# Delta recurrence of layer 2: from single steps to pairs of steps, with the key products read back from memory

## The chip, the cores and the metric

The kernel runs on the 8 NeuronCores of one Trainium2 chip, the same program on each, in one launch. A core has TensorE (matrix products into PSUM), VectorE, ScalarE and GpSimd (element-wise work on 128 partitions), SyncE (SP here), which only issues transfers, and 16 DMA engines. The metric is the device time of the slowest core in microseconds.

## The reference, cut to what matters

The program is a network of four layers; only the attention part of layer 2 is touched. It is a delta rule over a batch of 8 sequences of 512 steps, one sequence per core, with 16 heads of dimension 8. Query q and key k are normalised to length 1. For each sequence and head, with an 8x8 state that starts at zero:

```
v_old  = k_t . state
delta  = clip(v_t - v_old, -1, 1)
state += clip(0.9 * k_t (outer) delta, -1, 1)
m      = max |state| ; if m > 10: state *= 0.9
o_t    = clip(state . q_t, -1, 1)
```

A core works through the S = 512 steps of its sequence, with head and value index on the 128 partitions (head h, value lane e at partition 8h+e). Since the key has length 1, the inner clip of the update never binds, and since the cap of 10 is hardly ever reached, the kernel first computes all deltas without it and repeats the recurrence slowly (delta_with_shrinking, L1720) only if a state went over 9.99 times. Then the delta of step t is clip(v_t + sum over s < t of c(s,t) delta_s), with c(s,t) = -0.9 k_s . k_t for the head of the partition. These key products can be made ahead; the chain of clips can't.

Beside the recurrence runs the feed-forward part of the same layer: E = 8 experts, each an up matmul to 512 with GELU and a down matmul to 128, weighted by a router and summed into g. Its work fills TensorE and ScalarE and isn't part of the chain.

## The kernel before

Layer 2 runs four stages that concern us, each closed by a barrier of all engines: delta_project (L1412), delta_and_experts (L1494), delta_with_shrinking (a test of one number) and delta_output (L1803).

delta_project computes k, q and v by three matmuls (L1438), evicts them on ScalarE (L1457), squares k and q (L1461), sums the squares per head by a matmul (L1442), takes the root (L1464), and VectorE clamps, inverts (L1485) and multiplies (L1487), for k and then q. Eight matmuls (L1449) spread the key's 8 dimensions over the lanes of a head; ScalarE and VectorE copy the results to keys (L1467, L1490). GpSimd makes the spreading matrix (L1430) and clears gather (L1432). ScalarE also writes -v into r (L1459).

delta_and_experts cuts the 512 steps into 32 chunks of 16. For each chunk GpSimd multiplies 16 keys by the 32 keys of this and the next chunk (L1632, 512 elements per partition), TensorE sums this over the head's lanes times -0.9 (L1653), ScalarE copies it into a ring of 6 chunks, gram (L1692). VectorE then does, per step: clip r of the step into delta (L1589); at most one filler; a two-element scan (L1603) that adds this delta's share to the next step's r; an update of r of all later steps in the 32-step window (L1610). The instructions wait through one semaphore on the result they need, the wide update being off the chain for all but the step after next. Fillers serve the chunk before: one product key times delta (L1549), eight scans of 16 elements that add up the states (L1554, one per key dimension), one maximum (L1556), and the base of the chunk after next: two products of the keys with the last state (L1568) and two sums (L1573), added to r by L1598. So what a chunk two or more away adds comes through the states on VectorE.

The order on the other engines is written out by hand, expert by expert: TensorE four up matmuls (L1667), four chunks' gram matmuls, sixteen down matmuls of the expert before (L1678); ScalarE the GELUs (L1705), the gram copies and the weighting (L1715); GpSimd the outer products and one addition to g per expert (L1644). At the end VectorE finishes the last chunk's states, reduces the peaks (L1621), TensorE transposes them (L1684) and VectorE writes the flag (L1625). SP issues nothing in this stage.

delta_output multiplies states by q (L1815, two of eight on GpSimd), sums by matmuls (L1843) and projects.

## Time and profile before

| | |
|---|---|
| median of three runs | 951.15 us (950.74 to 951.57) |
| profiled execution, its own time | 951.9 us |
| its span, first to last instruction, slowest core (core 2) | 950.1 us |
| spans of the eight cores | 943.9 to 950.1 us |
| VectorE busy in the span | 625.7 us (66%) |
| TensorE busy | 662.0 us (70%) |
| ScalarE busy | 338.3 us (36%) |
| GpSimd busy | 150.4 us (16%) |

The span is the time between the first and the last instruction of one core. The time of an execution contains it and a little around it. Busy shares are means over the four layers, which have different limits; the stage of the change is cut out below. TensorE's granted clock is given as a part of 2.4 GHz: 1.00 is 2.4 GHz and 0.50 is 1.2 GHz, the only two levels; a value between is a mean over a stretch. A matmul of fp32 operands stands in the trace as two records, each with a weight load.

### The profile page before, as it was taken

The numbers are of one execution on the slowest core, as the hardware profiler recorded it, in microseconds if no ns is written. First come the engines' busy times: TensorE is split into PE (matmuls) and PEld (weight loads), VectorE is DVE, ScalarE is ACT, GpSimd is POOL, SyncE is SP. The second block draws the span as 40 slices with busy tenths as digits, with TensorE's granted clock in tenths as the row PEclk, the third lists the DMA queues.
The fourth block names the chain that finished last, engine by engine and source line by source line (L and its number), as shares of the span: only waits on it lengthen the run. The fifth ranks groups of instructions, "written<-read, shape, count | busy, mean of one in ns | idle before, by whom it ended". The sixth has DMA issues, their size and how long they took to land. (4 is left out here: it accounts for less than half of the span.)

```text
span 950.1 us, 13615 instructions; the slowest of 8 cores (943.9 to 950.1 us)
## 1 busy us (share of the span) xinstructions
PE 662.0 (70%) x3962; PEld 389.6 (41%) x3962; DVE 625.7 (66%) x3098; ACT 338.3 (36%) x787; POOL 150.4 (16%) x229
## 2 busy tenths in 40 slices
PE   1599799999589996257353545365044899995996
PEld 0344346666355665112131323144012556653564
DVE  4866256665446783347999999999963557631643
ACT  2245356554445563124102211122002446663221
POOL 0100024443213331104102201211012100000000
PEclk9999799999785999559666775778566859995999
DMA  4320575000200000320000000000002510000000
GB/s 122 73 65 0 85 140 177 1 2 1 53 1 1 1 2 7 110 69 1 1 1 1 0 1 1 1 0 1 1 6 72 151 50 2 1 1 1 1 1 11
DMA packets 32042, 28.90 MB, mean 30 GB/s; under 512 B 6704, under 2 KB 27600, under 8 KB 31840
## 3 DMA queue, kind: packets, MB, share of 16 engines
q1 hardware_dynamic: 31968, 28.03, 12.2%
q8 instruction: 32, 0.52, 0.2%
q14 instruction: 42, 0.34, 0.1%
HBM read 27.72 MB, written 5.55 MB: 35 GB/s over the span
## 5 line engine op out<-in xcount | busy, mean ns | idle before, releaser
L1610 DVE SCALAR_TENSOR_TENSOR l_steps<-d_gram,l_steps 128x30 f32<-128x30 f32 (+3 forms) x510 | 129.0, 253 | 0.0
L1653 PE MATMUL ps<-d_outer,d_minus_beta 128*128 128x512 f32 (+1 forms) x64 | 52.8, 947 | 105.8 <-ACT d_gram L1692 66.5
L889 POOL TENSOR_SCALAR a_probs<-a_probs,a_rinv 128x512 f32<-128x512 f32 (+3 forms) x128 | 76.6, 612 | 147.5 <-DVE a_rinv L1075 147.5
L1603 DVE TENSOR_TENSOR_SCAN l_steps<-d_gram,l_steps 128x2 f32<-128x2 f32 x511 | 84.1, 165 | 1.8
L1692 ACT ACTIVATE d_gram<-ps 128x512 f32<-128x512 f32 (+1 forms) x32 | 18.9, 591 | 175.6 <-DVE l_steps L1610 168.9
L1589 DVE TENSOR_SCALAR l_steps<-l_steps 128x1 f32<-128x1 f32 x512 | 74.0, 144 | 2.1 <-ACT d_gram L1692 1.9
L1653 PEld LDWEIGHTS ps<-d_outer,d_minus_beta 128*128 128x128 f32 x64 | 15.0, 276 | 139.1 <-issue 88.6
L931 PE MATMUL ps<-a_KT,a_QT 64*128 64x512 f32 (+3 forms) x256 | 69.0, 598 | 2.5 <-ACT a_probs L1002 1.0
L1554 DVE TENSOR_TENSOR_SCAN l_states<-d_one,l_states,d_change 128x16 f32<-128x16 f32 x248 | 69.6, 281 | 0.3
L1062 DVE TENSOR_REDUCE a_top<-ps 128x1 f32<-128x512 f32 x64 | 41.4, 686 | 36.9 <-PE ps L931 36.9
L942 PE MATMUL ps<-ident,a_probs 128*128 128x128 f32 x416 | 62.0, 289 | 4.5 <-ACT a_PT L1015 3.2
L942 PEld LDWEIGHTS ps<-ident,a_probs 128*128 128x128 f32 x416 | 45.6, 144 | 44.0 <-POOL a_probs L889 38.5
L955 PE MATMUL ps<-a_PT,a_V 128*64 128x128 f32 x832 | 61.8, 287 | 0.0
L1002 ACT ACTIVATE a_probs<-ps,a_top 128x512 f32<-128x512 f32 x64 | 43.4, 683 | 41.0 <-DVE a_top L1062 41.0
L2379 ACT ACTIVATE a_PT<-ps 128x512 f32<-128x512 f32 (+1 forms) x96 | 45.4, 527 | 34.8 <-PE ps L2223 22.6
L955 PEld LDWEIGHTS ps<-a_PT,a_V 128*64 128x64 f32 x832 | 45.3, 140 | 11.9 <-issue 11.8
L1002 ACT ACTIVATE a_probs<-a_biased,a_top 128x128 f32<-128x128 f32 (+3 forms) x64 | 35.4, 554 | 34.3 <-DVE a_top L1057 34.2
L1057 DVE CUSTOM_DVE_ANT_0 a_biased<-ps,bias,a_null_s 128x128 f32<-128x128 f32 (+3 forms) x64 | 32.7, 548 | 20.5 <-PE ps L931 20.3
L1632 POOL TENSOR_TENSOR d_outer<-l_key 128x512 f32<-128x512 f32 (+1 forms) x32 | 33.0, 1042 | 58.4 <-PE ps L1653 35.5
L1090 DVE COPY a_PT<-ps 128x512 f32<-128x512 f32 (+3 forms) x64 | 37.1, 580 | 6.8 <-PE ps L942 6.8
L1678 PEld LDWEIGHTS ps<-l_w,d_hT 128*128 128x128 f32 x256 | 38.4, 236 | 7.5 <-issue 5.6
L1678 PE MATMUL ps<-l_w,d_hT 128*128 128x128 f32 x256 | 37.7, 318 | 1.5 <-ACT d_hT L1705 1.5
(391 smaller groups left out, 1345.3 us busy)
## 6 DMA issues: line engine op xcount, KB each, us to landing
copies<-table SPq DMA_DIRECT2D x1, 5120.0 KB, 34.8
bias<-copies SPq DMA_DIRECT2D x4, 1024.0 KB, 12.8
l_w<-in_L_ffn_W_dram SPq DMA_DIRECT2D x16, 256.0 KB, 5.9
bias<-in_all_latents_dram SPq DMA_DIRECT2D x8, 256.0 KB, 5.2
l_wg<-in_L_ffn_wg_dram SPq DMA_DIRECT2D x8, 192.0 KB, 5.1
l_wu<-in_L_ffn_wu_dram SPq DMA_DIRECT2D x8, 192.0 KB, 4.9
l_wd<-in_L_ffn_wd_dram SPq DMA_DIRECT2D x8, 192.0 KB, 5.1
a_wq<-in_L_attn_Wq_dram SPq DMA_DIRECT2D x2, 512.0 KB, 4.4
```

The lines of the kernel that those rows point to most:

```text
L889: nc.gpsimd.tensor_scalar(probs[:, n % PROBS, 0:width], probs[:, n % PROBS, 0:width], rinv[:, n:n + 1], 1.0, ALU.mult, ALU.mult).then_inc( ...
L931: nc.tensor.matmul(c.ps[n % S_BANKS][:, 0:a.keys(m) * P], queries, keys, start=True, stop=True).then_inc(scored, 1)
L942: last = nc.tensor.transpose(c.ps[T_BANK + side][:, k * P:(k + 1) * P], probs[:, n % PROBS, k * P:(k + 1) * P], c.ident[:])
L955: last = nc.tensor.matmul(c.ps[O_BANK + group % 2][DH * side:DH * (side + 1), (m % GROUP) * P:(m % GROUP + 1) * P], a.values(w, m, side, k ...
L1002: nc.scalar.activation(probs[:, n % PROBS, 0:width], src, ACT.Exp, bias=top[:, n:n + 1], scale=-1.0 if a.bias is not None else 1.0, accum_ ...
L1554: pieces.append(lambda d=d, start=start: nc.vector.tensor_tensor_scan(k.states[:, j, d, :], one[:], change[:, d, :], start, ALU.mult, ALU. ...
L1589: chain.mark(nc.vector.tensor_scalar(share, k.r[:, t:t + 1], -CLAMP, CLAMP, ALU.max, ALU.min))
L1603: chain.mark(nc.vector.tensor_tensor_scan(pair(S + t + 1, S), row[:, s:s + 2], pair(t, 2 * S + 1), 0.0, ALU.mult, ALU.add))
L1610: last = nc.vector.scalar_tensor_tensor(out=k.r[:, rest], in0=row[:, s + 2:n], scalar=share, in1=k.r[:, rest], op0=ALU.mult, op1=ALU.add)
L1653: nc.tensor.matmul(c.ps[gram_banks[j % 2]][:, 0:CHUNK * width(j)], minus_beta[:], outer[:, j % 2, :, 0:width(j)], start=True, stop=True).t ...
L1678: last = nc.tensor.matmul(c.ps[4 + d % 2][:, q * P:(q + 1) * P], hT[:, d % 2, f, q * P:(q + 1) * P], k.w2[:, d, f, :], start=f == 0, stop= ...
L2379: nc.scalar.activation(PT[:, late % 2, hl, part_at[part]:part_at[part] + widths[part]], c.ps[exp_banks[n % 3]][:, 0:widths[part]], ACT.Exp ...
```

## The change

The recurrence goes two steps at a time. CHUNK stays 16; PAIR = 8 is the number of pairs in a chunk, COUPLES = 256 the number of all pairs. A pair (a, b) of steps is one "source" and one "target". For each target there is a line of 3 groups of SLOTS = 29 elements in terms and in bounds. Two slots in each group belong to each source that is still felt directly, at most WIDE - 1 = 13 pairs back; the slots of the base and of the cut follow. One scan instruction with the operations subtract and min runs over the three groups of one target, from the first slot in use to the end: 61 + 2n elements, where n is the number from sources(t), 6 to 13 in the steady state. It yields the negated first delta and the second delta of the pair in two places of results.

Per pair p VectorE issues: the scan of p; the products of pair p-1 with its key products for the targets from p+1 on (share over later, 6 elements per target, up to 12 targets, in two instructions where the ring of 64 targets wraps); a wait for the scan; the product of pair p for target p+1 alone (6 elements); at the third pair of each chunk the product of the state sum in PSUM with the head mask (128 elements), else at most one filler; a wait for the product. Fillers now work on groups of 64 steps: for each of 8 key dimensions a product, a scan and a maximum of 64 elements, 24 per group, of which the last group's stand behind the loop in 12 pairs (mark, then link with a wait). There are waits at a chunk's start (kept, gram_copied or gram_loaded), at its third pair (gathered, based) and at its seventh (base_copied).

The base of later targets goes through TensorE: ScalarE copies a chunk's deltas into delta (two small copies, kept), TensorE turns them (matmul with the identity), ScalarE copies the turned block (tcopied), TensorE adds its product with the turned keys to the state sum (gathered), VectorE masks it (masked), TensorE multiplies it with key3 onto start3 (based), and ScalarE copies 24 elements into the base slots (base_copied).

The key products of chunks 0 and 1 are made as before, in four halves of 8 steps x 42 columns (336 elements) by GpSimd, TensorE and ScalarE. All others are made block by block (a block is 128 steps, 8 chunks): eight fills of two matmuls with 32 rows and 210 columns each, from keys masked per head (own_key, four copies of 512 elements on ScalarE) and key3, then a copy of 420 elements into block_gram by ScalarE. SP writes each block to the new DRAM tensor grams in eight transfers (16 partitions x 16 heads x 42 floats, so pieces of 168 bytes), waits for all, and loads each chunk back with one transfer into a ring of 4 (128 partitions x 672 floats = 344 KB, every head's block read eight times). Block 0's fills stand ahead of the experts' work; the fills of block b+1 stand in the third to sixth chunk of block b, two per chunk.

The experts' work is spread over the chunks: two ups in each of chunks 0 to 4 and one in each of chunks 5 to 26, two downs (each four matmuls of 128 columns) in each of chunks 3 to 5 and one in each later chunk. A down's weighted result is added in PSUM by a matmul with the identity (add_up), and VectorE adds the sum to g once, at the end. GpSimd has nothing in the loop.

delta_project gains: memsets on GpSimd of bounds (1914 elements), terms (6090 elements) and 30 small ones, on VectorE the pair products, key3, start3, size, first bases, minus_beta and two memsets; on TensorE one matmul of 256 columns and four transposes of k; on ScalarE two copies of the turned keys. The order becomes k, v, q, and q's normalisation comes behind the key's new work.

states is now [P, DN, S] in memory instead of chunk by chunk; delta_output and slow_step are adapted to it.

The diff, cut to its core:

```diff
-                    dve.wait_ge(gram_copied, j + 1)
-                    for s in range(CHUNK):
-                        chain.mark(nc.vector.tensor_scalar(share, k.r[:, t:t + 1], -CLAMP, CLAMP, ALU.max, ALU.min))
-                        if s < len(fillers):
-                            chain.mark(fillers[s]())
-                        dve.wait_ge(dve_done, clipped)
-                            chain.mark(nc.vector.tensor_tensor_scan(
-                                pair(S + t + 1, S), row[:, s:s + 2], pair(t, 2 * S + 1), 0.0, ALU.mult, ALU.add))
-                            last = nc.vector.scalar_tensor_tensor(
-                                out=k.r[:, rest], in0=row[:, s + 2:n], scalar=share, in1=k.r[:, rest], op0=ALU.mult,
-                                op1=ALU.add)
...
+                def scan_of(p):
+                    at = BASE - 2 * sources(p) - 1
+                    return nc.vector.tensor_tensor_scan(
+                        line(results, p % (2 * PAIR)), line(terms, term_at(p)), line(bounds, bound_at(p)), 0.0,
+                        ALU.subtract, ALU.min)
+                def share(p, first, n):
+                    to = bass.AP(tensor=terms[:].tensor,
+                                 offset=terms[:].offset + term_at(first) * 3 * SLOTS + BASE - 2 * (first - p),
+                                 ap=[[(LAG + TERM_RING) * 3 * SLOTS, P], [1, 2], [3 * SLOTS - 2, n], [SLOTS, 3]])
+                    return nc.vector.tensor_tensor(
+                        to, coefs, both(p).unsqueeze(2).unsqueeze(3).broadcast_to([P, 2, n, 3]), ALU.mult)
...
+                        scan_at = chain.n
+                        if p > 0:
+                            parts = later(p - 1)
+                            for part in parts:
+                                    chain.mark(share(p - 1, *part))
+                            dve.wait_ge(dve_done, scan_at)
+                        if p + 1 < COUPLES:
+                            chain.mark(share(p, p + 1, 1))
+                        ready = chain.n
+                        if i == 2 and m >= 1:
+                            dve.wait_ge(gathered, m)
+                            nc.vector.tensor_tensor(gathered_state[:], c.ps[state_bank][:, 0:P], k.same_head[:],
+                                                    ALU.mult).then_inc(masked, 1)
+                        elif group >= 0 and not (i == 0 and m % PER_GROUP == 0):
+                                chain.mark(filler(group, n_filler))
+                        dve.wait_ge(dve_done, ready)
...
+                    if i == 0 or m == EARLY:
+                        sp.wait_ge(gram_copied, fill_number(b, fills))
+                        for w in range(b * PER_BLOCK, (b + 1) * PER_BLOCK):
+                            sp.dma_start(
+                                bass.AP(tensor=c.grams.tensor, offset=c.grams.offset + w * H * CHUNK * wide,
+                                        ap=[[wide, CHUNK], [CHUNK * wide, H], [1, wide]]),
+                                block_gram[CHUNK * at:CHUNK * (at + 1), :, 3 * PAIR * at:3 * PAIR * at + wide]
+                            ).then_inc(written, 16)
+                        sp.wait_ge(written, 16 * PER_BLOCK * (b + 1))
+                    if m >= RING:
+                        sp.wait_ge(batch_done, m - RING + 1)
+                    sp.dma_start(gram[:, m % RING].rearrange("p s t -> p (s t)"), ...
...
+                for m in range(CHUNKS):
+                    if m >= 1:
+                        pe.wait_ge(kept, m)
+                        nc.tensor.matmul(c.ps[turn_bank][rows_of(m - 1), 0:P], k.delta[:, two_chunks(m - 1)], c.ident[:],
+                                         start=True, stop=True).then_inc(turned, 1)
+                        for n in downs_of(m - 1):
+                            add_up(n)
+                        if m >= 2:
+                            pe.wait_ge(masked, m - 1)
+                            nc.tensor.matmul(c.ps[state_bank][:, 0:P], c.ident[:], gathered_state[:], start=True, stop=False)
+                        pe.wait_ge(tcopied, m)
+                        nc.tensor.matmul(c.ps[state_bank][:, 0:P], k.turned_key[rows, (m - 1) % 2, b * P:(b + 1) * P],
+                                         turned_delta[rows, :], start=m == 1, stop=True).then_inc(gathered, 1)
+                    for x, n in enumerate(downs_of(m)):
...
+                    for n in ups_of(m):
...
+                    for b, n in fills_of(m):
+                        fill(b, n)
```

## Rows read from the trace of the kernel before

**Rows 1.** The page, its head.
```profile
span 950.1 us, 13615 instructions; the slowest of 8 cores (943.9 to 950.1 us)
```

**Rows 2.** Windows of the stage: stretch, length, busy (records) per engine, clock, DMA.
```profile
core 2: us, PE busy (x) PEld busy (x) DVE busy (x) ACT busy (x) POOL busy (x), PEclk, DMA share, GB/s
433.80:436.80 3.00, 1.83 (x4) 0.59 (x4) 1.13 (x2) 0.60 (x1) 2.66 (x3) 1.00 0.02 5
436.80:694.30 257.50, 115.46 (x381) 64.54 (x380) 254.51 (x1993) 46.59 (x96) 40.20 (x38) 0.69 0.00 1
694.30:698.50 4.20, 0.37 (x1) 0.08 (x1) 3.20 (x14) 0.00 (x0) 0.00 (x0) 0.50 0.00 0
```

**Rows 3.** The page's costliest groups: busy us, mean ns, idle before.
```profile
L1610 DVE SCALAR_TENSOR_TENSOR l_steps<-d_gram,l_steps 128x30 f32<-128x30 f32 (+3 forms) x510 | 129.0, 253 | 0.0
L1603 DVE TENSOR_TENSOR_SCAN l_steps<-d_gram,l_steps 128x2 f32<-128x2 f32 x511 | 84.1, 165 | 1.8
```

**Rows 4.** Timeline of VectorE, one undisturbed step: start us, length us, instruction.
```profile
514.89 0.14 DVE L1589 TENSOR_SCALAR l_steps<-l_steps 128x1 f32<-128x1 f32 x1
514.96 0.24 DVE L1554 TENSOR_TENSOR_SCAN l_states<-d_one,l_states,d_change 128x16 f32<-128x16 f32 x1
515.11 0.14 DVE L1603 TENSOR_TENSOR_SCAN l_steps<-d_gram,l_steps 128x2 f32<-128x2 f32 x1
515.17 0.23 DVE L1610 SCALAR_TENSOR_TENSOR l_steps<-d_gram,l_steps 128x26 f32<-128x26 f32 x1
515.33 0.14 DVE L1589 TENSOR_SCALAR l_steps<-l_steps 128x1 f32<-128x1 f32 x1
```

**Rows 5.** Timeline where GpSimd multiplies: VectorE's wide update, GpSimd's products.
```profile
438.48 2.11 POOL L1632 TENSOR_TENSOR d_outer<-l_key 128x512 f32<-128x512 f32 x2 [0.26 <-PE ps L1653]
439.53 1.10 DVE L1610 SCALAR_TENSOR_TENSOR l_steps<-d_gram,l_steps 128x28 f32<-128x28 f32 x1
```

**Rows 6.** Timeline of VectorE in the last chunk, a step without a filler.
```profile
693.00 0.15 DVE L1589 TENSOR_SCALAR l_steps<-l_steps 128x1 f32<-128x1 f32 x1
693.18 0.16 DVE L1603 TENSOR_TENSOR_SCAN l_steps<-d_gram,l_steps 128x2 f32<-128x2 f32 x1
```

**Rows 7.** Single lines of VectorE: minimum, median and maximum ns, first and last start.
```profile
L1603 DVE TENSOR_TENSOR_SCAN l_steps<-d_gram,l_steps x511: 129/146/1006, 437.0 to 694.0; 128x2 f32<-128x2 f32 x171
L1554 DVE TENSOR_TENSOR_SCAN l_states<-d_one,d_change x8: 173/180/182, 449.5 to 453.3; 128x16 f32<-128x16 f32 x8
L1568 DVE TENSOR_TENSOR d_given<-l_keys,l_states x60: 202/211/1000, 454.2 to 685.5; 128x64 f32<-128x64 f32 x60
L1549 DVE TENSOR_TENSOR d_change<-l_keys,l_steps x32: 279/282/1359, 449.0 to 694.4; 128x128 f32<-128x128 f32 x32
```

**Rows 8.** TensorE at both clocks (windows), up matmuls, and a small matmul with its reader.
```profile
620.00:624.00 4.00, 4.00 (x16) 3.20 (x15) 4.00 (x38) 0.00 (x0) 0.00 (x0) 0.50 0.00 0
652.00:656.00 4.00, 2.94 (x26) 2.94 (x27) 4.00 (x31) 2.04 (x6) 1.31 (x2) 1.00 0.00 0
...
626.66 3.60 PE L1667 MATMUL ps<-xnT,l_w 128*128 128x512 f32 x8
...
396.20 0.40 PE L1324 MATMUL ps<-ident,l_weight 128*32 128x128 f32 x1 [3.54 <-DVE l_weight L1367]
396.64 0.27 ACT L1341 ACTIVATE r_weightT<-ps 32x128 f32<-32x128 f32 x1 [2.85 <-PE ps L1324]
```

**Rows 9.** DMA: issues with KB and us to landing; ns of SP's own issue.
```profile
x<-in_L_attn_latents_dram SPq DMA_DIRECT2D x1, 256.0 KB, 3.4
table<-pb_minus SPq DMA_DIRECT2D x1, 40.0 KB, 1.8
...
L1311 SPq DMA_DIRECT2D l_w<-in_L_ffn_W_dram x16: 357/596/2949, 392.9 to 406.5; - x16
```

**Rows 10.** The projection stage: timeline of two instructions, and one group of GpSimd.
```profile
418.99 3.35 DVE L1485 RECIPROCAL p_length<-p_length 128x512 f32<-128x512 f32 x1
423.17 7.41 PE L1449 MATMUL ps<-l_key,l_spread 128*128 128x512 f32 x12 [4.14 <-DVE l_key L1487]
...
L1432 POOL MEMSET l_gather<- 128x1024 f32 x1 | 1.0, 951 | 0.0
```

More of the change, by code:

```diff
@@ L1409, in __init__, with couples @@
         self.over = sb("over", [1, 1], I32)
+def couples(t):
+    return t.rearrange("p (n two) -> p n two", two=2)
 def delta_project(nc, c, k):
@@ L1491, in delta_project @@
+                chain.wait()
         st.end()
```

578 lines of the change are left out of this document (389 added, 189 removed).

## Prediction

> **What bounds the kernel now.** The time to explain is that of the profiled execution, 951.9 us around a span of 950.1 [rows 1]; the median of three runs is 951.15, so my sum is made against 951.9 and I take 0.75 off at the end. I cut the span by the stage that the change rewrites [rows 2]: 3.0 us until VectorE starts its first step, 257.5 us of recurrence, 4.2 us of tail. In the 257.5 VectorE is busy 254.5, TensorE 115.5, ScalarE 46.6, GpSimd 40.2 and the DMA engines nothing. Two of VectorE's three instructions per time step are the dearest groups there [rows 3]. So the order of VectorE's instructions sets the end, and everything else has room.
>
> The timeline shows one step undisturbed [rows 4]: clip at 514.89, a filler at 514.96, the two-element scan at 515.11, the wide update at 515.17, next clip at 515.33. A step is 0.44 us; 512 make 225. The other 32 us come where GpSimd multiplies: the wide update, 0.23 us in rows 4, takes 1.10 while two outer products run on GpSimd [rows 5]. With GpSimd out of the loop this goes.
>
> Rows 4 give two more things. A 16-element scan (0.24) holds the next instruction back only 0.15, so an independent successor starts 0.08 before its predecessor's recorded end. A dependent one starts 0.03 after it (0.15 at 693.00, successor at 693.18 [rows 6]).
>
> **The new step: 256 pairs.** A pair is a scan over all sources, the products of the pair before for later targets, the product for the next pair, and a filler. The chain is scan, own product, next scan.
> - Scan: a line of 61+2n elements with n from 6 to 13, mean 80. Two elements take 0.146, sixteen without a pointer 0.180 [rows 7]: 2.4 ns an element, so 0.146+78x0.0024 = 0.335. From below, 1.1 ns (the slope of a product) gives 0.23; from above the extremes of the two rows (129 and 182) give 3.8 ns and 0.44.
> - Later products: 6(12-i) elements for the i-th pair of a chunk, mean 51, by 1.1 ns (0.211 at 64 elements, 0.282 at 128 [rows 7]) 0.197; they lie under the scan's latency, 0.255+0.115 = 0.37 against 0.365.
> - Own product, 6 elements: 0.211-58x0.0011 = 0.15. Its access patterns have four dimensions and no row has such a one; 0.15 from below, 0.21 from above (64 plain elements).
> - Sum: 0.335+0.03+0.15+0.03 = 0.545, with 0.02 for the later products standing in the way 0.565.
>
> A filler (64-element product or maximum) ends in the shadow of the own product. A 64-element scan does not: 0.24+48x0.0024 = 0.355, which delays the next pair by 0.15; 7 groups x 8 are in the loop, 8.4 us. The 31 masking products (128 elements from PSUM) cost some 0.13 more than a short filler, 4 us. Thus 256x0.565+8.4+4 = 157 us.
>
> On the scan's slope the Trainium skill (DVE: opcode table, instruction layouts, handler registers and perf-mode slots, section 6) says that tensor_tensor_scan runs at half throughput, which speaks against putting 80 elements where 2 were. At 0.96 GHz (VectorE: DVE Perf Modes, Specifications) that is an estimate of 2.08 ns an element; the rows show 2.4. By the page the loop would be 6 us shorter than my sum.
>
> **What is added to the loop.** (a) Start. VectorE needs the first two half products; GpSimd 336 elements, TensorE, ScalarE as before: 3 us, no change. But chunk 2 needs its key products through memory. ScalarE makes four masked copies and four half copies (4.9 us from stage start), TensorE eight fills of 420 columns (0.9x420/512 = 0.75 each at the full clock [rows 8]), done at 11. SP then issues eight writes at 0.5 (0.36 to 0.6 in the issue row [rows 9]) and waits 2 for the last (1.8 for the nearest write, 40 KB): 17. The load of 344 KB takes 4 (256 KB in 3.4 [rows 9]): 21. Chunks 0 and 1 are 9.1 us of VectorE work from 3.0; 9 us are lost. Inside this, chunk 1 also waits for its base, as TensorE starts the loop only after the fills; this is part of the same 9.
> (b) TensorE per chunk. At the full clock a 128-column fp32 matmul takes 2.94/13 = 0.23, at half clock 4.00/8 = 0.5; an up matmul 3.60/4 = 0.9 and (by its columns) 1.7 [rows 8]. A plain chunk has four of 128 columns (turn, add, identity, gather), four down, two small, one up: 3.3 us at full, 6.2 at half clock, against 4.95 of VectorE. VectorE waits at its third pair for the gather, some 1.65 into the chunk, and at its seventh for the bases, at 4.1. From the last scan: two small ScalarE copies, matmul (0.44 to its reader), copy 0.27 [rows 8], add, identity, gather: 1.4 into the chunk at full clock, no stall; 2.3 at half clock.
> (c) Chunks with fills (12). Each adds two fills in one bank, 0.75+0.55+0.75 = 2.05 full, 3.4 half. At full clock +0.4 for each of the eight in blocks 1 and 2, and +7.6 in chunks 2 to 5, where two downs and two ups coincide: 11. At half clock 62. Which clock? TensorE full at 1.2 GHz for 4 us was at 2.4 afterwards, and 73% busy it stayed at 2.4 [rows 8]; the plain chunk asks 67%. I take one fifth at half: 16 us. The other chunks by the same fifth 4, and 1.0 for each of the last five, without ups and so likely at 1.2 GHz: 9.
> (d) Blocks 1 to 3: fills end in the block's sixth chunk, write and load need 10 us, two chunks are 10: 1 us each, 3.
> Loop: 157+9+16+9+3 = 194, against 257.5: -63.5.
>
> **Outside the loop.** Tail: the last 24 fillers are now 12 pairs with a wait behind each, 4x(0.38+0.67+0.38) = 5.7, where one product, eight scans and a maximum stood; with the sum out of PSUM (0.7) +3.2 in all. Projection stage: a q normalisation (reciprocal 3.35 [rows 10]) moves behind the key's new work, some dozen instructions of 0.2 to 0.35; spreading (7.41 for twelve of sixteen records [rows 10]) starts behind one more matmul and four transposes. GpSimd's memsets of 1914 and 6090 elements (0.95 per 1024 [rows 10]) last until 418 and hold VectorE's fast modes off as in rows 5, its 30 small ones end at 423, before VectorE asks at 426. The key is ready no earlier than now; +2.5 (0 to +5). The output stage reads the same 512 elements per lane: 0. GpSimd's eight additions go to TensorE (b).
>
> 951.9-63.5+3.2+2.5 = 894.1; less 0.75: **893 us**.
>
> **Rivals.**
> A. TensorE's clock is low half of the time, and the gather is what VectorE waits for: (c) 36, other chunks 15, loop 220, **920**. For it: the clock was 0.69 in the loop [rows 2], and a chain of small matmuls is no dense work. Against: the old work came in bursts with pauses, the new is spread.
> B. Pairs are cheaper: scans at the lower bound and clock full: 256x0.50, waits 9+11+4, loop 165, **865**. For it: 1.1 ns on products. Against: the scan rows.
> C. The products come late from memory: eight writes of 256 pieces of 168 B. No row shows such a write; 16-partition pieces cost SP up to 1 us each and the landing up to 6: +8 in each of four blocks, **926**. Beside it: the Trainium skill (DMA: Bandwidth & Descriptors, Specifications) says that under 512 B a transfer turns into read-modify-write; no run shows its price here.
> D. Slower: TensorE at 1.2 GHz all through becomes the bound. Plain chunks 6.2, fill chunks 9.5 and more: 157+9+62+20+5+3 = 256; with 5.7 outside **957**. It decides from a clock of 0.55 in the loop. Against: such a TensorE would be full, and full it rose to 2.4 GHz [rows 8].
> Not a rival but the width of the forecast: four-dimensional patterns that add 0.05 to 0.1 a pair give 906 to 919.
>
> **Chances.** Forecast 0.58, A 0.17, B 0.1, C 0.1, D 0.05. The forecast's own range is 878 to 908; A, B and C stretch it to 865 to 930. A measurement tells 0.2% (1.9 us) from no change: faster 0.94, same 0.01, slower 0.05.
>
> **What would show it.** The pair's period: 0.56 with a short filler, 0.71 with a scan. The scan of 80 elements at 0.33. VectorE's idle before the first chunk-2 scan and at the third pairs, which should be large only in chunks 1 to 6. A granted clock over 0.85 in the loop. Landing of the products within 4 us, writes within 6. The projection stage longer by 0 to 5. I am wrong if the pair is over 0.65, if VectorE idles over 60 us in the loop, or if the stage's gain is given back elsewhere.

## The result, and the profile after

The changed kernel takes 965.49 us (median of four runs, 961.09 to 988.41) against 951.36 for the kernel before beside it: a ratio of 1.0139, 95% interval 1.0115 to 1.0164. Ratios with an interval leave out executions in which the cores of one die show a lower clock than the others, so they are not quite the quotient of the medians. The kernel is slower, by less than 2% but beyond the interval; forecast were 893 us. The profiled execution took 961.09 us around a span of 959.3 us on core 6, 9.2 us more than the 951.9 against which the sum was made. The page of the changed kernel, with the groups that answer to [rows 1, 3] (busy us, mean ns, idle before and what ended it):

```profile
span 959.3 us, 13880 instructions; the slowest of 8 cores (929.8 to 959.3 us)
...
L1723 DVE TENSOR_TENSOR_SCAN d_results<-l_terms,l_bounds 128x81 f32<-128x81 f32 (+9 forms) x256 | 80.6, 315 | 40.2 <-ACT l_terms L1995 22.5
...
L1735 DVE TENSOR_TENSOR l_terms<-d_gram,d_results 128x6 f32<-128x6 f32 (+11 forms) x521 | 74.1, 195 | 0.0
...
L1862 PE MATMUL ps<-l_key,d_own_key 32*128 32x210 f32 x128 | 36.4, 448 | 8.2 <-ACT d_block_gram L1953 7.6
L1995 ACT ACTIVATE l_terms<-ps 128x24 f32<-128x24 f32 (+1 forms) x31 | 6.6, 213 | 93.5 <-PE ps L1920 93.5
L1805 DVE TENSOR_TENSOR d_gathered_state<-ps,l_same_head 128x128 f32<-128x128 f32 x31 | 9.0, 291 | 58.5 <-PE ps L1900 58.3
...
d_gram<-grams SPq DMA_DIRECT2D x30, 336.0 KB, 3.7
```

The spans of the eight cores now lie between 929.8 and 959.3 us; before they lay between 943.9 and 950.1. VectorE's work did shrink. The windows of core 6 (columns as in [rows 2]) show the whole loop, then a chunk with fills at 1.2 GHz, and a chunk without at 2.4 GHz:

```profile
core 6: us, PE busy (x) PEld busy (x) DVE busy (x) ACT busy (x) POOL busy (x), PEclk, DMA share, GB/s
436.15:699.30 263.15, 216.85 (x823) 147.91 (x822) 155.29 (x976) 76.79 (x257) 0.07 (x1) 0.68 0.20 45
...
633.80:645.90 12.10, 10.67 (x31) 6.99 (x30) 5.14 (x34) 3.21 (x11) 0.00 (x0) 0.50 0.21 29
651.60:656.90 5.30, 3.86 (x22) 2.59 (x22) 5.07 (x35) 1.91 (x8) 0.00 (x0) 1.00 0.25 78
```

VectorE's busy time in the loop fell from 254.5 us [rows 2] to 155.3, close to the forecast's 157, yet the loop grew from 257.5 to 263.2. TensorE went from 115.5 to 216.9 us busy. VectorE is idle for 108 us. The waits of core 6 say on whom (us in total, times, longest); the first line is ScalarE's own wait for the base, the others are VectorE's:

```profile
ACT l_terms L1995 <- PE ps L1920: 93.5, 30, 6.3
DVE d_gathered_state L1805 <- PE ps L1900: 58.3, 21, 6.7
...
DVE d_results L1723 <- ACT l_terms L1995: 22.5, 21, 2.8
...
DVE d_results L1723 <- DMA d_gram<-grams: 13.8, 3, 7.3
```

L1900 is the gather, L1920 the base: VectorE waits for TensorE's chain at two places (L1805, and L1723 through ScalarE's copy) and for memory at one. To see where they fall I took the starts of the first scan of every chunk as its borders. The fills of a chunk m weigh on VectorE's chunk m+1. On core 6:

| chunks | forecast, us | measured, us |
|---|---|---|
| 0 and 1 | 9.1 + 9 | 20.0 |
| 12 behind fills (3 to 6, 11 to 14, 19 to 22) | 59 + 16 | 133.3 |
| 7, 15, 23, ahead of a new block | 15 + 3 | 21.5 |
| the other 15 | 74 + 9 | 88.3 |

The loss stands in one row: the chunks behind fills last 11.1 us on average. A plain one lasts 4.67 to 5.35 us at the full clock. The timeline shows what is in such a chunk, here on core 2 (start, length, engine, line; in brackets the idle time before it and what ended it):

```profile
546.65 0.29 DVE L1723 TENSOR_TENSOR_SCAN d_results<-l_terms,l_bounds 128x75 f32<-128x75 f32 x1
...
547.17 0.97 PE L1862 MATMUL ps<-l_key,d_own_key 32*128 32x210 f32 x4
...
548.18 0.52 ACT L1953 ACTIVATE d_block_gram<-ps 128x420 f32<-128x420 f32 x1 [2.08 <-PE ps L1862]
...
548.75 0.97 PE L1862 MATMUL ps<-l_key,d_own_key 32*128 32x210 f32 x4 [0.61 <-ACT d_block_gram L1953]
549.76 0.52 ACT L1953 ACTIVATE d_block_gram<-ps 128x420 f32<-128x420 f32 x1 [1.06 <-PE ps L1862]
550.18 0.31 ACT L1970 ACTIVATE l_delta<-d_results 128x8 f32<-128x8 f32 x2
...
550.54 0.63 PE L1891 MATMUL ps<-ident,l_delta 128*32 128x128 f32 x2 [0.82 <-ACT l_delta L1970]
551.11 0.80 PE L1883 MATMUL ps<-d_weighted,ident 128*128 128x128 f32 x2
...
551.70 0.64 PE L1897 MATMUL ps<-d_gathered_state,ident 128*128 128x128 f32 x2
...
552.26 0.79 PE L1900 MATMUL ps<-d_turned_delta,l_turned_key 32*128 32x128 f32 x2
...
552.98 2.08 PE L1908 MATMUL ps<-l_w,d_hT 128*128 128x128 f32 x8
553.09 0.29 DVE L1805 TENSOR_TENSOR d_gathered_state<-ps,l_same_head 128x128 f32<-128x128 f32 x1 [4.14 <-PE ps L1900]
```

Read it from below. VectorE's third pair stands 4.14 us for the gather. The gather stands at the end of a chain that begins with ScalarE's copies of the deltas (L1970). The scan they need, the last of its chunk, ended at 546.94. But ahead of them in ScalarE's queue stand the copies of the two fills, with the second fill's matmuls between, until 550.18. From the end of the delta copies TensorE's chain runs almost wholly at 1.2 GHz: 2.6 us to VectorE's start.

### The profile page after: what moved, and what is told of

Its sections match the earlier page's. It is cut to its first block and busy times, and to the rows that moved or that the text cites. A ratio compares the mean times of both kernels' runs of the same rounds, so it can differ in the third digit from the quotient of the medians.

```text
span 959.3 us, 13880 instructions; the slowest of 8 cores (929.8 to 959.3 us)
## 1 busy us (share of the span) xinstructions
PE 765.2 (80%) x4412; PEld 475.3 (50%) x4412; DVE 540.2 (56%) x2114; ACT 371.2 (39%) x953; POOL 119.0 (12%) x225
## 5 line engine op out<-in xcount | busy, mean ns | idle before, releaser
L1723 DVE TENSOR_TENSOR_SCAN d_results<-l_terms,l_bounds 128x81 f32<-128x81 f32 (+9 forms) x256 | 80.6, 315 | 40.2 <-ACT l_terms L1995 22.5
L1735 DVE TENSOR_TENSOR l_terms<-d_gram,d_results 128x6 f32<-128x6 f32 (+11 forms) x521 | 74.1, 195 | 0.0
L1908 PE MATMUL ps<-l_w,d_hT 128*128 128x128 f32 x256 | 56.2, 392 | 0.0
L1927 PE MATMUL ps<-xnT,l_w 128*128 128x512 f32 x64 | 50.0, 888 | 1.6 <-ACT d_hT L1991 0.8
L1908 PEld LDWEIGHTS ps<-l_w,d_hT 128*128 128x128 f32 x256 | 48.7, 285 | 5.2 <-issue 2.7
L1862 PE MATMUL ps<-l_key,d_own_key 32*128 32x210 f32 x128 | 36.4, 448 | 8.2 <-ACT d_block_gram L1953 7.6
L1995 ACT ACTIVATE l_terms<-ps 128x24 f32<-128x24 f32 (+1 forms) x31 | 6.6, 213 | 93.5 <-PE ps L1920 93.5
L1805 DVE TENSOR_TENSOR d_gathered_state<-ps,l_same_head 128x128 f32<-128x128 f32 x31 | 9.0, 291 | 58.5 <-PE ps L1900 58.3
L1862 PEld LDWEIGHTS ps<-l_key,d_own_key 32*128 32x128 f32 x128 | 24.6, 234 | 29.6 <-issue 14.7
L353 PE MATMUL ps<-ident,xn 128*128 128x128 f32 x16 | 5.3, 434 | 40.0 <-ACT xn L373 40.0
```

The source lines that it names most:

```text
L1723: return nc.vector.tensor_tensor_scan(line(results, p % (2 * PAIR)), line(terms, term_at(p)), line(bounds, bound_at(p)), 0.0, ALU.subtract ...
L1735: return nc.vector.tensor_tensor(to, coefs, both(p).unsqueeze(2).unsqueeze(3).broadcast_to([P, 2, n, 3]), ALU.mult)
L1862: last = nc.tensor.matmul(bank_of(number)[:, x * cols:(x + 1) * cols], own_key[rows, 2 * (n // 4) + x, b * P:(b + 1) * P], k.key3[rows, b ...
L1908: last = nc.tensor.matmul(c.ps[down_bank][:, x * P:(x + 1) * P], hT[:, e % 2, f, q * P:(q + 1) * P], k.w2[:, e, f, :], start=f == 0, stop= ...
L1927: nc.tensor.matmul(c.ps[n % 2][:], k.w1[:, e, f * P:(f + 1) * P], c.xnT[:, 0, :], start=True, stop=True).then_inc(up_done, 1)
```

## The experiments

The experiments ran on three other chips: runs 1 to 4, runs 5 to 8, and runs 9 to 12. There the kernel before takes 975.5, 979.7 and 978.8 us, so each run is read as a ratio to the kernel before beside it; a figure in parentheses behind a ratio is its 95% interval, and runs 1 to 3 have none (their ratios are quotients of the medians). The times in us in the texts put down before runs 1 to 4 were reckoned from the first chip. "Loop" is from the first scan of chunk 0 to the last of chunk 31, smallest and largest of the eight cores in the profiled execution.

**1. No fills in the loop.** The fills of blocks 1 to 3 and their writes are left out; every block loads block 0's products again.

```diff
-            return [(b + 1, n) for n in (2 * (i - 2), 2 * (i - 2) + 1)] if b + 1 < blocks and 2 <= i <= 5 else []
+            return []
...
-                    if i == 0 or m == EARLY:
+                    if m == EARLY:
...
-                                 bass.AP(tensor=c.grams.tensor, offset=c.grams.offset + m * H * CHUNK * wide,
+                                 bass.AP(tensor=c.grams.tensor, offset=c.grams.offset + (m % PER_BLOCK) * H * CHUNK * wide,
```

> The kernel after, with the 24 fills of blocks 1 to 3 left out (their matmuls, ScalarE's copies and the eight writes per block); the loads stay 30 and read block 0's products again, so the deltas of later chunks are not the true ones. Theory F (the fills make VectorE wait: chunks 11 to 14 and 19 to 22 last 7.6 to 12.5 us where neighbours without fills last 4.8 to 5.1 on core 2): the twelve fill chunks fall to 5 to 6.9, the loop from 238 to 263 to about 190 to 220, the time from 965 to about 905 to 930, and the granted clock of the loop rises above 0.8. Rival G (the round trip of the base through ScalarE, TensorE and VectorE is too long in any chunk with experts' work): the fill chunks stay above 8 us and the time above 945.

Measured: 901.77 us (897.66 to 901.86), 0.924 of 975.5; loop 178.2 to 183.2 us. The forecast's sum without its terms for these fills and their memory is a loop of 194-16-3 = 175, so pairs, loads, bases on TensorE and the spread experts work nearly as forecast. All of the loss and more comes with the fills of the later blocks and their writes, which this run leaves out together.

**2. The fills on 128 rows.** Each fill's matmuls read all rows instead of the 32 of their head group, so the later blocks' products are wrong sums. Columns, count and order of instructions are unchanged.

```diff
-                    rows = slice(32 * (n % 4), 32 * (n % 4 + 1))
+                    rows = slice(0, P)
```

> The kernel after, with each fill matmul reading 128 rows instead of 32 (same columns, same number of instructions; the sums run over four times the heads, so the products are other numbers). Theory C (matmuls on 32 rows are what leaves the clock at 1.2 GHz while TensorE is busy all the time): the granted clock in chunks 11 to 14 and 19 to 22 rises from 0.50 to 0.70 to over 0.9, these chunks fall from 7.6 to 12.5 us to about 7, the loop to about 215, the time to about 930. Rival H (the rows do not matter, the pauses of TensorE behind ScalarE's copies do): clock and time stay as in the kernel after, 960 to 970.

Measured: 965.6 us (953.98 to 1009.16), 0.990; loop 233.2 to 242.7. Chunks 11 to 14 and 19 to 22 now stand at a granted clock of 1.00 and last 6.6 to 7.3 us, except chunk 11 on cores 0 and 7 (0.96 and 0.86, 8.3 and 8.7 us). Chunk 12 of core 2, first in the changed kernel, then here:

```profile
537.00:547.20 10.20, 8.77 (x32) 5.99 (x31) 5.10 (x33) 2.88 (x9) 0.00 (x0) 0.67 0.11 35
...
557.90:565.00 7.10, 5.54 (x30) 3.98 (x30) 4.97 (x32) 3.00 (x10) 0.00 (x0) 1.00 0.16 51
```

The order of instructions, and with it TensorE's pauses behind ScalarE's copies, is the same, so the clock fell in the changed kernel by the rows and not by the pauses. The clock and the chunks came as theory C had them, but not the time: chunks 7, 15 and 23 became 8.0 to 14.5 us, with 3.3 to 9.9 us of waiting for a load at the end. VectorE now reaches the block's border before the memory does.

**3. No experts.** Ups, downs, GELUs, weighting and sums are left out.

```diff
         def ups_of(m):
+            return range(0)
...
         def downs_of(m):
-            if m < 3:
-                return range(0)
+            return range(0)
...
-                dve.wait_ge(added, downs)
-                nc.vector.tensor_tensor(c.g[:], c.g[:], c.ps[sum_bank][:].rearrange("p (q d) -> p q d", d=D),
-                                        ALU.add).then_inc(marked, 1)
```

> The kernel after, with the experts' ups, downs, GELUs, weightings and additions left out of the loop, all else in place. Theory F: fill chunks lose 3 to 4 us of TensorE work at half clock (2.1 for the down, 1.9 for the up) and fall to about 6 to 8; chunks 3 to 6 to 6; plain chunks 5.0; the loop about 200, the time 905 to 925, though the clock is at 0.50 nearly all the time. Rival G: the base's round trip alone is longer than a chunk and the time stays above 940.

Measured: 953.28 us (two executions, 950.76 and 955.8), 0.977; loop 221.6 to 234.8, where 200 were expected: chunk 1 lasts 14.4 to 20.4 us and chunks 7, 15 and 23 last 8.0 to 13.1, again with waits for a load. From chunk 2 on the clock is 0.50, and still the chunks behind fills last only 7.6 to 8.4 us and plain ones 5.1 to 5.6. So the low clock by itself costs a plain chunk some 0.5 us; dear is the low clock together with fills and experts on TensorE, where a chunk's matmuls no longer fit.

**4. The order of ScalarE.** The first fill goes ahead of the ups on TensorE, and the copy of the second goes behind the next chunk's delta copies and its turned block.

```diff
+                    for b, n in fills_of(m)[:1]:
+                        fill(b, n)
                     for n in ups_of(m):
...
-                    for b, n in fills_of(m):
+                    for b, n in fills_of(m)[1:]:
                         fill(b, n)
...
+                        for b, n in fills_of(m - 1)[1:]:
+                            copy_fill(b, n)
                         for n in ups_of(m - 1):
                             e, f = divmod(n, f_tiles)
                             act.wait_ge(up_done, n + 1)
...
-                    for b, n in fills_of(m):
+                    for b, n in fills_of(m)[:1]:
                         copy_fill(b, n)
```

> The kernel after, same instructions, other order: TensorE makes the first fill of a chunk ahead of the up matmuls, and ScalarE copies the second fill only in the next chunk, behind the copies of the deltas and of the turned block. Theory O (half of what a fill chunk loses is order: ScalarE cannot copy the deltas before the second fill is copied, and TensorE pauses 0.6 us between the fills): each of the twelve fill chunks is 1.5 to 2.5 us shorter, the time about 940 to 950. Rival H' (TensorE at 1.2 GHz is full and only its work counts): at most 0.6 us per fill chunk, the time 957 to 965.

Measured: 971.1 us (954.34 to 1005.09), 0.985 (0.969 to 1.000); loop 210.0 to 241.1. In blocks 2 and 3 the chunks behind fills (11 to 14, 19 to 22) last 5.4 to 6.1 us where the clock is full, 10.0 to 11.0 where it is at 1.2 GHz against 11.5 to 12.5 in the changed kernel, and chunks 7, 15, 23 up to 15. So each such chunk is shorter by about what theory O had, and the time is not: by the interval it is not clear of the kernel before.

**5. The changed kernel beside the later runs.**

> The changed kernel itself, beside the reordered ones on one chip. If the chip of the runs so far is only slower as a whole (kernel before 975.5 there against 951.4), the changed kernel should stand at 1.014 of the kernel before again, about 985 to 990 us, and the reordered one (0.985 of before) would have gained 2 to 3%. If the reordering gained nothing and that chip merely treats the two kernels differently, the changed kernel comes out near 970 here and the order of ScalarE explains nothing of the loss.

Measured: 986.8 us (981.07 to 1011.43), 1.0087 (1.0045 to 1.0128); loop 240.0 to 261.6. The ratio is a little nearer to 1 than on the first chip, the sign is the same. Between the two ratios, 1.009 and 0.985, the reordering of run 4 is worth some 2.4%, with some 1.6% to either side.

**6. Order, and the fills a chunk earlier.**

```diff
-            return [(b + 1, n) for n in (2 * (i - 2), 2 * (i - 2) + 1)] if b + 1 < blocks and 2 <= i <= 5 else []
+            return [(b + 1, n) for n in (2 * (i - 1), 2 * (i - 1) + 1)] if b + 1 < blocks and 1 <= i <= 4 else []
```

> The reordered kernel (first fill ahead of the ups, the second fill's copy behind the next chunk's correction copies) with each block's fills one chunk earlier (second to fifth chunk of a block instead of third to sixth). Theory of late memory: the eight writes and the load go out a chunk (5 to 6 us) sooner, the waits at the starts of chunks 8, 16 and 24 (3 to 11 us each with the reordering) fall to 0 to 4 us, and chunks 7, 15 and 23 (7.5 to 15 us) to 5 to 8: 12 to 20 us off the reordered kernel, about 0.965 of the kernel before. Rival, the clock alone: the waits moved with the clock, the time stays within 5 us of the reordered kernel and the slow chunks are the fill chunks at the lower clock.

Measured: 966.4 us (956.18 to 970.2), 0.985 (0.976 to 0.993); loop 193.6 to 244.0. The waits went as the theory of late memory said (at the starts of chunks 8, 16 and 24 at most 1.9 us on any core), but the time is the rival's: the slowest core gained nothing. On cores 0, 1, 3, 4 and 7 the clock stood at 1.2 GHz in chunks 10 to 13 and 18 to 21, on cores 2 and 6 in chunks 10 to 13 only. On core 5 the same program kept 2.4 GHz there and had a loop of 193.6. The windows of the two cores in block 2's fills show a TensorE without a gap at either level:

```profile
core 4: us, PE busy (x) PEld busy (x) DVE busy (x) ACT busy (x) POOL busy (x), PEclk, DMA share, GB/s
537.60:579.70 42.10, 42.10 (x119) 27.51 (x118) 19.86 (x126) 11.08 (x38) 0.00 (x0) 0.50 0.14 33
558.60:569.20 10.60, 10.60 (x31) 7.06 (x30) 4.97 (x31) 2.77 (x9) 0.00 (x0) 0.50 0.09 32
...
core 5: us, PE busy (x) PEld busy (x) DVE busy (x) ACT busy (x) POOL busy (x), PEclk, DMA share, GB/s
540.00:550.00 10.00, 10.00 (x52) 6.65 (x50) 8.96 (x59) 4.43 (x16) 0.00 (x0) 1.00 0.17 61
```

Core 4 had waited 0.6 us at chunk 8 for its load and fell to 1.2 GHz in chunk 9, ahead of the fills; core 5 had not waited and had not fallen. But core 2 had not waited either and fell in the same chunk, so a wait is not what every fall needs. In blocks 2 and 3 of this kernel the chunks with fills of 32 rows then kept the level at which they were entered. That is no rule for all such chunks: in block 1 (chunks 3 and 4), where two ups and later two downs of a chunk stand beside the fills, the clock rose to 1.00 on every core, and in the changed kernel it went up and down inside them.

**7. All three.** As the run before this, with the fills on 128 rows (again wrong sums).

> The kernel of the run before this one with the fill matmuls over all 128 rows instead of 32; the later blocks' products are then wrong sums, the time is what is read. Theory of the clock: the granted clock stays at 1.00 in the chunks with fills on every core, each of them 5.3 to 6.1 us, the eight cores' spans draw together (within 15 us instead of 25 to 57), and with the memory early enough the slowest core ends 10 to 25 us ahead of the same kernel on 32 rows, about 0.945 of the kernel before. Rival: the rows do nothing once the order is mended (its fill chunks were at 5.35 to 6.1 us on most cores): within 5 us of the kernel on 32 rows.

Measured: 925.95 us (924.03 to 932.58), 0.945 (0.940 to 0.951); loop 196.5 to 200.2 on all cores. The ratio is the one that the clock theory named, the gain over run 6 (40 us) is more than its 10 to 25. The same chunk of core 4 in both kernels, TensorE's timeline; first 32 rows:

```profile
560.79 1.76 PE L1862 MATMUL ps<-l_key,d_own_key 32*128 32x210 f32 x4
...
564.92 2.08 PE L1908 MATMUL ps<-l_w,d_hT 128*128 128x128 f32 x8
```

and 128 rows, with the window of the chunk:

```profile
546.50:551.80 5.30, 5.30 (x32) 4.03 (x31) 4.83 (x31) 2.84 (x10) 0.00 (x0) 1.00 0.20 65
...
548.46 1.16 PE L1908 MATMUL ps<-l_w,d_hT 128*128 128x128 f32 x8
...
549.82 0.96 PE L1862 MATMUL ps<-l_key,d_own_key 128*128 128x210 f32 x4
```

The instructions are the same, only the rows of the fills differ. With 32 rows core 4 stays at 1.2 GHz from 537.6 to 579.7 us; with 128 it too fell in chunk 9 (0.59), and was back at 1.00 in chunk 11. A small part of the gain isn't the clock: where both kernels stood at 1.00, chunks 10 to 13 of core 5 took 5.5 to 5.8 us with 32 rows and 5.1 to 5.4 with 128. That is 0.4 us a chunk, some 5 us in twelve; why is open.

**8 and 12. A kernel that computes everything.** ScalarE copies the block's 128 key columns once for each head, scaled by -0.9 inside the head and 0 outside (a ring of four fills), so that a fill of 128 rows gives the right sums; the fills have two PSUM banks (the base moves beside the turned block); and the fills of block b+1 run from the last chunk of block b-1, one per chunk, to the fifth chunk of block b, its last two chunks with two (block 1, which has no such start, has four in chunk 1).

```diff
-        own_key = st.sb("own_key", [P, H // 4, S])
+        own_key = st.sb("own_key", [P, H // 4, P])
+        lone_key = st.sb("lone_key", [P, 4, 2, P])
...
+                            last = nc.scalar.activation(lone_key[:, n % 4, x, :], k.key[:, b * P:(b + 1) * P], ACT.Copy,
+                                                        scale=beta_head[:, head:head + 1])
...
-                    rows = slice(32 * (n % 4), 32 * (n % 4 + 1))
+                    rows = slice(32 * (n % 4), 32 * (n % 4 + 1)) if b == 0 else slice(0, P)
...
-            b, i = divmod(m, PER_BLOCK)
-            return [(b + 1, n) for n in (2 * (i - 2), 2 * (i - 2) + 1)] if b + 1 < blocks and 2 <= i <= 5 else []
+            b, i = divmod(m + 1, PER_BLOCK)
+            first, last = ((0, 1), (1, 2), (2, 3), (3, 4), (4, 6), (6, 8), (8, 8), (8, 8))[i] if b > 0 else (
+                (0, 0), (0, 0), (0, 4), (4, 5), (5, 6), (6, 8), (8, 8), (8, 8))[i]
+            return [(b + 1, n) for n in range(first, last)] if b + 1 < blocks else []
```

> A kernel that computes everything, built on these findings: the later blocks' fills on all 128 rows, with the keys of one head masked for them by ScalarE (two copies of 128x128 per fill, in a ring of four), two banks for the fills, and the fills spread from two per chunk in four chunks to mostly one per chunk, the last of a block one chunk earlier than in the changed kernel. If the three causes (ScalarE's order, the lower clock with 32 rows, the late memory) are the whole of the loss, the loop comes to 190 to 205 us on all cores and the kernel to 0.93 to 0.955 of the kernel before. If ScalarE's added masking (48 copies of about 0.3 us) takes the slack that hid the base copy, the seventh pair waits 0.5 to 1 us in each of 18 chunks and the gain over the kernel of the earlier fills is gone (0.965).

> The full kernel once more, beside the one with the earlier fills, so that the two have the same chip: 0.925 to 0.942 of the kernel before, as in its first run.

Measured: 915.01 us (908.8 to 922.58), 0.933 (0.924 to 0.943), and the second time 914.52, 0.936 (0.929 to 0.944); loop 185.5 to 194.5 and 183.9 to 192.9. In both runs chunks 11 to 14 and 19 to 22 last 4.7 to 5.3 us on all cores: ScalarE's masks cost nothing visible. What the masks, the second bank and the spreading give each was not taken apart.

**9. Order and clock mended, the memory not** (runs 4 and 2 together).

> The reordered kernel with the fill matmuls on 128 rows (wrong sums in the later blocks), the fills left in the third to sixth chunk of a block: order and clock mended, the memory not. If the late memory is a cause of its own once the clock holds, chunks 7, 15 and 23 last 8 to 13 us and the chunks after them begin with a wait of 3 to 8, the loop takes 215 to 230 us against 196.5 to 200.2 with the fills a chunk earlier, and the kernel stands at 0.965 to 0.98 of the kernel before. If it is none, the loop stays within 5 us of 200 and the kernel at 0.945.

Measured: 942.2 us, 0.963 (0.956 to 0.970); loop 201.3 to 221.3. Chunks 7, 15 and 23 last 7.5 to 11.5 us, with 2.9 to 6.8 us of waiting at the end. The loop is better than I expected of it, as the clock mostly recovers within two or three chunks of each wait. On core 0 of this kernel SP's queue shows where the time is:

```profile
510.50 4.90 SPq L1699 DMA_DIRECT2D grams<-d_block_gram  x8
521.16 4.88 SPq L1707 DMA_DIRECT2D d_gram<-grams  x4
```

From the first write to the load that may follow the last write's landing are 10.7 us; the chunk that needs it starts at 525.1, 3.9 us later. Write and load are 14.6 us up to that scan, and two chunks at the new pace are 10.

**10. Clock and memory mended, the order not** (the changed kernel with the edits of runs 2 and 6).

> The changed kernel's own order with the fills a chunk earlier and on 128 rows (wrong sums in the later blocks): clock and memory mended, ScalarE's order not. Each chunk with fills then pays ScalarE's two fill copies ahead of the correction copies: 6.6 to 7.3 us by the run with 128 rows against 5.1 to 5.4 in the reordered one, so 1.5 to 2 us in 12 chunks: a loop of 215 to 222 us, about 0.965 of the kernel before. Rival, the order costs only where the clock is low: the loop is within 5 us of 200 and the kernel at 0.945.

Measured: 938.4 us, 0.960 (0.953 to 0.966); loop 202.2 to 217.0. Chunks 11 to 13 and 19 to 21 last 6.6 to 7.4 us where the clock is 1.00, against 4.9 to 5.6 in run 7: 1.75 us for each, and that is the order alone. VectorE's wait for the gather says the same, here in chunk 11 of core 0 of this kernel and then of core 5 of run 7, both at a clock of 1.00:

```profile
541.79 0.29 DVE L1805 TENSOR_TENSOR d_gathered_state<-ps,l_same_head 128x128 f32<-128x128 f32 x1 [2.06 <-PE ps L1900]
...
545.22 0.29 DVE L1805 TENSOR_TENSOR d_gathered_state<-ps,l_same_head 128x128 f32<-128x128 f32 x1 [0.30 <-PE ps L1900]
```

The memory is hidden here on most cores, since VectorE is slower on its way to it.

**11. The full kernel with the fills ended one chunk earlier.**

```diff
-            first, last = ((0, 1), (1, 2), (2, 3), (3, 4), (4, 6), (6, 8), (8, 8), (8, 8))[i] if b > 0 else (
-                (0, 0), (0, 0), (0, 4), (4, 5), (5, 6), (6, 8), (8, 8), (8, 8))[i]
+            first, last = ((0, 2), (2, 3), (3, 4), (4, 6), (6, 8), (8, 8), (8, 8), (8, 8))[i] if b > 0 else (
+                (0, 0), (0, 0), (0, 4), (4, 6), (6, 8), (8, 8), (8, 8), (8, 8))[i]
```

> The full kernel of before (whole fills by ScalarE's masks, spread) with the fills of each block ended one chunk earlier again: two in the chunk ahead of the block, then 1, 1, 2, 2. The waits at the starts of chunks 8, 16 and 24 were 0 to 4.3 us with a chunk ahead of them of up to 8.9 instead of 4.7, and the write landed up to 10 us after its last issue; five microseconds more of lead take these to 0 to 1, and the loop from 185.5 to 194.5 to 180 to 187 on all cores: 3 to 7 us off the slowest core, ratio 0.985 to 0.997 to the full kernel. Rival: the fill of the chunk ahead of the block waits for the write of the block before (one buffer), ScalarE stands in it and the base copy is late: no gain, or up to 5 us of loss.

Measured: 904.78 us (901.07 to 911.26), 0.926 (0.919 to 0.933) of the kernel before, 0.989 of the full kernel (run 12) by the two medians, though the two intervals overlap; loop 177.0 to 181.5 on all cores. No chunk after chunk 2 waits for memory on any core, and from chunk 8 to 24 the clock is 1.00 on all. Windows of its slowest core, the loop and a chunk behind fills:

```profile
461.30:641.50 180.20, 155.55 (x824) 111.91 (x822) 153.07 (x976) 90.14 (x305) 0.34 (x1) 0.91 0.32 66
527.20:532.30 5.10, 5.10 (x31) 3.93 (x31) 4.89 (x34) 3.27 (x13) 0.00 (x0) 1.00 0.24 72
```

VectorE does in 180 us what took 263 in the changed kernel; the clock is 0.91 instead of 0.68. This version is faster than the kernel before and the changed one.

The runs by which of the three things they mend, each beside the kernel before on its own chip:

| mended | us | ratio to before | loop, us |
|---|---|---|---|
| none (run 5) | 986.8 | 1.009 | 240 to 262 |
| order (4) | 971.1 | 0.985 | 210 to 241 |
| clock (2) | 965.6 | 0.990 | 233 to 243 |
| order, memory (6) | 966.4 | 0.985 | 194 to 244 |
| order, clock (9) | 942.2 | 0.963 | 201 to 221 |
| clock, memory (10) | 938.4 | 0.960 | 202 to 217 |
| all three (7) | 926.0 | 0.945 | 197 to 200 |

The causes hide each other. By the ratios, from all three mended, taking away the clock's mending costs 3.9% of the kernel before (39 us, of which some 5, by run 7, aren't the clock itself), the memory's 1.8% (18 us), the order's 1.5% (14 us): 7.2% in sum, where 6.4% (62 us) lie between the first and the last row. Each of these differences is known to some 1% of the kernel before, so all three are clear of zero, but memory and order are not clear of each other. Earlier fills bring nothing (0.985 against 0.985) while the slowest core's clock is low, and 1.8% when it isn't. Memory alone was not run.

## Why the prediction was wrong, by its own steps

- **The bound before and the pair: right.** The scan is 0.315 us (forecast 0.335). Its length in use goes from 61 to 87 elements and 0.285 to 0.329 us, 1.7 ns an element where the sum had 2.4. The product of 6 elements is 0.169 (0.15), the later ones 0.221 on average (0.197), so the four-dimensional patterns cost some 0.02 each, and the period of a pair held. A plain chunk is 4.9 us, and 32 of them would be the 157 of the sum.
- **Outside the loop: nearly right.** The first scan starts at 436.15 us, the first step did at 436.83 (forecast +2.5, measured -0.7). The flag (L1829, from 706.42 to 706.56) is written 7.3 us behind the loop, where it was 4.15 (forecast +3.2, measured +3.1). The rest of the kernel got 1 us longer (forecast 0).
- **(a) The start: right.** 23.1 us from VectorE's first instruction in the stage to the chunk that needs the first load (forecast 21), 11 us lost (9).
- **(b) Plain chunks: right at 2.4 GHz, low at 1.2.** At 2.4 GHz no wait. At 1.2 GHz 6.8 to 7.1 us where I had TensorE's 6.2; and the last three chunks took 6.4 to 7.0, that is 1.5 to 2.0 more than a plain one, where I had 1.0 for each of five. All plain chunks together lost 14 us where I had 9.
- **(c) The fills: the step that failed, three times.** First, the way to the gather was counted in (b) from ScalarE's two small copies right behind the last scan, and (c) added nothing to it for the fills. But in ScalarE's queue the next chunk's delta copies stand behind both fill copies (they started at 550.18, where their scan had ended at 546.94), and the second fill's matmuls wait for the first copy. At the full clock a chunk with two fills was put at 4.9+0.4 = 5.3 us; with its own order it lasts 6.6 to 7.4 (run 10), and 5.1 to 5.35 came only with the order mended (run 7, chunks 11 to 13). Second, one fifth at 1.2 GHz. The rule behind it, that a TensorE which is full rises to 2.4, came from [rows 8], whose matmuls had 128 rows. The fills have 32, and in run 6 chunks with them sat at 1.2 GHz with every microsecond filled; in the changed kernel TensorE was 10.67 of 12.10 us busy in such a chunk. With 128 rows, and nothing else changed, the clock was 1.00 there (run 2). The clock of the twelve chunks behind fills on core 6 was 0.50 to 0.85, mean 0.63. Third, the arithmetic: with the two ends given there, 11 us at full and 62 at half clock, one fifth at half is 0.8x11+0.2x62 = 21, not 16. The measured loss is 74 us. With 1.75 for the order in each of twelve chunks the two ends become 32 and 83. A mean clock of 0.63 is 0.26 of the time at full and 0.74 at half, and 0.26x32+0.74x83 = 70: an estimate, but one that leaves little of the 74 without a cause.
- **(d) Memory: low.** Forecast were 10 us for write and load against two chunks of 10. In the changed kernel block 0's took 13.9 us on core 6 (row below), and the three later blocks cost 7 us instead of 3. With the other two causes mended the same path costs 1.8%, or 18 us (run 9 against run 7).
- **The slowest core.** The sum was made for one core. With 32 rows the clock of the fill chunks differed from core to core, and the time is the maximum: on the first chip core 2 had a loop of 237.6 us and core 6 one of 263.2.
- **The rivals.** A (920) named the wait on the gather, which is the largest on VectorE (58.3 us), and its 15 us for the other chunks was met (14), but it sized the half clock in the chunks behind fills without ScalarE's order: 36 where 74 were measured. D (957) ended nearest to the 961.09 of the profiled execution. It had the place right, TensorE at 1.2 GHz too full for a chunk with fills, but that its number came so near is in part luck: it has no term for ScalarE's order. Its condition, a clock of 0.55 all through, was not met (0.68), and most plain chunks returned to 2.4 GHz. I gave it 0.05, because "full it rose". C (926) is the smaller part of the loss. The rule of the Trainium skill on small writes, named there, was not tested; what core 6 of the changed kernel shows is 7.75 us from the first of eight writes to the load behind them, and the load landed at 456.1:

```profile
442.17 3.81 SPq L1699 DMA_DIRECT2D grams<-d_block_gram  x8
449.92 7.19 SPq L1707 DMA_DIRECT2D d_gram<-grams  x4
```

- **Its own signs.** The pair's period was as named (0.55 with a short filler, 0.70 with a scan). VectorE's idle time (108 us against 60) and the clock in the loop (0.68 against 0.85) stood against the forecast.

On the clock the traces show falls where TensorE had waited (the chunks after 8, 16 and 24 in run 9, and in most cases in runs 6 and 7), and 42.10 us of 42.10 busy at 1.2 GHz with fills of 32 rows. They also show short falls with no wait for memory (chunks 9, 21 and 25 in run 1). The Trainium skill (TensorE: Matmul & The Clock Gate, What's actually happening) says that the clock's level follows how busy the array has recently been. By that rule the falls behind waits are as measured; the 42.10 us are not, if "busy" is read off the records as I did, and there the measurement decides.

Open: what it is in fills of 32 rows that lets the clock fall or stay low, since in run 6 the level was left with 128 rows and not with 32, while elsewhere it was left with 32 too; why one core falls and another doesn't; and what the last three chunks would gain, which stand at 1.2 GHz wholly or mostly in every run and last 6.0 to 7.0 us each with the experts.

## What to carry to other kernels

An in-order engine ties together what you put in its queue: before an extra copy is costed at nothing, list what stands behind it on that engine and who waits for it. Work that fills an engine's idle time must be priced at the clock which that work itself brings about, and for the slowest core, not the one profiled. And when several causes lie over each other, mend them together and take them away one at a time: here the order or the clock mended alone was worth some 2% and earlier fills on top of the order nothing, while from the kernel with all three each was worth 1.5 to 3.9%.

## What the runs showed of the hardware that I had not expected

- With fills of 32 rows TensorE stayed at 1.2 GHz for 42 us in which its records leave no gap; with the same on 128 rows it came back to 2.4 GHz (10.60 against 5.30 us for a chunk, runs 6 and 7). In chunks with more other matmuls beside the fills it came back with 32 rows as well (chunks 3 and 4 of run 6).
- One program ran its fill chunks at 2.4 GHz on one core and at 1.2 on another of the same chip, loops of 193.6 and 244.0 us (run 6).
- Chips treat the kernel before differently, 951.4 us on the first and 975.5 to 979.7 on three others, but the ratios of the changed one on two of them were close (1.014 and 1.009).
- Eight writes in pieces of 168 B took 3.8 and 4.9 us to issue on the two cores shown, and 7.75 and 10.7 us until the load behind them went out; over all runs and cores that second time lay between 6.4 and 14.9 us.
